# Mixture-of-experts feed-forward on one core: the second product (w2) rewritten from four passes of 28 steps to seven block products of 14 steps

### What does this kernel compute?

```python
def _L0_ffn_ref(x, gate_w, w1, w2, w3):
    ...
    E = 8
    TOP_K = 2
    D = 1024
    M = 3584
    ...
    x_rep_sort = jnp.take(x_flat, sort_idx // TOP_K, axis=0)
    group_sizes = jnp.bincount(idx_flat, length=E).astype(jnp.int32)
    h = jax.lax.ragged_dot(x_rep_sort, w1, group_sizes)
    h = jax.nn.silu(h) * jax.lax.ragged_dot(x_rep_sort, w3, group_sizes)
    out_sort = jax.lax.ragged_dot(h, w2, group_sizes)
    ...
x = x + _L0_xattn_ref(_layernorm(x, axis=-1), ctx_512, L0_xattn_W_k, L0_xattn_b_k, L0_xattn_ln_gamma, L0_xattn_ln_beta)
x = x + _L0_ffn_ref(_layernorm(x, axis=-1), L0_ffn_gate_w, L0_ffn_w1, L0_ffn_w2, L0_ffn_w3)
```

### Which lines change?

The second product is computed in the same seven-product way as the first. Its seven passes run over 14 steps (one for each pair) instead of four passes over 28: 98 steps in a slot instead of 112, each step with the same 12 matmul groups. The right operands are seven forms of the hidden block (four sums of blocks more in each pair, on VectorE), stored as seven blocks instead of four; the left operands are blocks of w2 and four sums of them. The sums of w2 are made during the first product: GpSimd issues for each pair a load of two 128 x 1024 pieces, VectorE makes four sums, and GpSimd stores them to a buffer in device memory (w2s). After each pass the results are added to running sums on VectorE (and some copies on ScalarE); after passes 1, 4, 5 and 6 a quarter of the output goes out, and after passes 0, 2 and 3 the next rows are transposed in. Raw buffers are three deep; split buffers stay two deep.

```diff
...
-STEPS = 4 * MT
-LOADS = (3 * MT // 2, MT // 2)
+STEPS = EP * PAIRS
...
+DEEP = 3
...
+EVENTS = 2 * EP + 1
...
+TURNS = {0: 1, 2: 2, 3: 3}
+BLOCK_IN = {0: 0, 1: 1, 3: 2, 4: 3}
+TAIL_IN = 3
...
 SLOTS = 2 * T // (2 * HALF) + E - 1
 META = 16
...
+def w2_buffer(t):
+
+    return t % DEEP if t < LATE or t % DEEP == 2 else DEEP + t % DEEP
+
+
+def h_buffer(t):
+
+    return t % DEEP if t < LATE else DEEP + t % DEEP
+
+
+def uses(buffer, t):
+
+    return sum(buffer(i) == buffer(t) for i in range(t)), sum(buffer(i) == buffer(t) for i in range(STEPS))
...
+        w2s = nc.dram_tensor("w2s", [PAIRS, 2, P, D], F32, kind="Internal").ap()
 
...
-        rawh = [[flat13[1][:, i * COLS:(i + 1) * COLS] for i in range(2)],
-                [part[:, i * COLS:(i + 1) * COLS] for i in range(2)]]
+        raw2 = [flat13[0][:, 0:HALF], flat13[0][:, HALF:2 * HALF], part[:, 2 * COLS:2 * COLS + HALF],
+                xg_0[:, 0:HALF], xg_0[:, HALF:2 * HALF]]
+        rawh = [flat13[1][:, i * COLS:(i + 1) * COLS] for i in range(DEEP)]
+        rawh += [w2v[:, 0:COLS], w2v[:, COLS:2 * COLS], part[:, 0:COLS]]
+
+        whole = [hid[:, d, :] for d in range(4)]
+        other = [w2v[:, 0:COLS], w2v[:, COLS:2 * COLS], part[:, 0:COLS], part[:, COLS:2 * COLS]]
+        stage = [w2v[:, 0:D], xg_0[:, :]]
...
+            def load_w2(e, t):
+
+                m, (stored, tile, half) = t % PAIRS, W_FORM[t // PAIRS]
+                b = w2_buffer(t)
+                cs = slice(half * HALF, (half + 1) * HALF)
+                if stored:
+                    sp.dma_start(raw2[b], w2s[m, tile, :, cs]).then_inc(s_raw2[b], 16)
+                else:
+                    sp.dma_start(raw2[b], w2v_in[bass.ds(e, 1), :, 2 * m + tile, cs].rearrange("e p d -> (e p) d")
+                                 ).then_inc(s_raw2[b], 16)
+
+            def load_h(t):
+
+                b = h_buffer(t)
+                sp.dma_start(rawh[b], hd[t % PAIRS, H_FORM[t // PAIRS]]).then_inc(s_rawh[b], 16)
+
+            def store_pair(s, i):
 
                 sp.wait_ge(s_hid, s * (PAIRS * 3) + i * 3 + 3)
-                sp.dma_start(hd[bass.ds(i * 4, 4)].rearrange("q p n -> p q n"), hid[:, :, :]).then_inc(s_hst, 16)
...
+            def split_done(s, t):
+
+                sp.wait_ge(s_w2lo, s * STEPS + t + 3)
+                sp.wait_ge(s_hlo, s * STEPS + t + 3)
...
-                        store_hidden(s, i)
-
+                        store_pair(s, i)
+
+                    sp.wait_ge(s_wlo, s * PRODUCTS + (PRODUCTS - EP))
+                    for t in range(2):
+                        load_w2(e, t)
+                    sp.wait_ge(s_wlo, s * PRODUCTS + PRODUCTS)
                     sp.wait_ge(s_hst, s * (PAIRS * 16) + PAIRS * 16)
-                    sp.wait_ge(s_wlo, s * PRODUCTS + (PRODUCTS - EP))
...
-                    store_hidden(s, PAIRS - 1)
-                    loads(e, s, 0, 1, MT // 2 - 1)
-                    sp.wait_ge(s_hst, s * (PAIRS * 16) + PAIRS * 16 + 16)
-                    for par in range(2):
-                        step(e, s, 0, MT // 2 - 1, par)
-                    for c in (1, 2):
-                        loads(e, s, c, 0, MT // 2)
-
...
+                    for t in range(DEEP, STEPS):
+                        if t < LATE or t % DEEP == 2 or t >= LATE + DEEP:
+                            split_done(s, t - DEEP)
+                        if t == LATE:
+                            sp.wait_ge(s_xt, s * 16 + 32)
+                        load_w2(e, t)
+                        if t == PAIRS - 1:
+                            sp.wait_ge(s_hst, s * (PAIRS * 16) + PAIRS * 16 + 16)
+                            sp.wait_ge(s_sst, s * (PAIRS * 16) + PAIRS * 16 + 16)
+                        if t == 2 * PAIRS - 1:
+                            sp.wait_ge(s_w2st, s * (PAIRS * 32) + PAIRS * 32)
+                        if t == LATE:
+                            sp.wait_ge(s_xv, s * 4 + 4)
+                        load_h(t)
+                        if t == LATE + DEEP - 1:
+                            load13(e_next, 0, 0)
+                        elif t == LATE + DEEP:
...
+            def results_out(s, p, cols):
+
+                if p == 0:
+                    for d in (0, 2):
+                        pass_done(s, p, d)
+                        act.wait_ge(s_hst, s * (PAIRS * 16) + PAIRS * 16 + 16)
+                        copy(in_sbuf(whole[d], cols), in_psum(pair[d], cols)).then_inc(s_acc[d], 1)
+                elif p == 5:
+                    for d in range(4):
+                        act.wait_ge(s_yv, s * 4 + d + 1)
+                        copy(in_sbuf(other[d], cols), in_psum(pair[d], cols)).then_inc(s_acc[d], 1)
...
+            def scaled_rows(s, p):
+
+                k = OUTS[p]
+                nh = HALVES_OUT[k][1]
+                act.wait_ge(s_wt, s + 1)
+                for j in (1, 3):
+                    act.wait_ge(s_yt, s * 20 + 5 * k + (j + 2 if k == 3 else 5) + 5)
+                    nc.scalar.activation(ys[k][j], pair[j][:, 0, :], ACT.Copy, scale=wt_s[:, j * 2 + nh:j * 2 + nh + 1]
+                                         ).then_inc(s_acc[j], 1)
...
+                def step(t):
+                    w2_hi(s, t)
+                    h_hi(s, t, cols)
+
+                next_quads(s, 0, -1)
+                for p in range(EP):
+                    block = BLOCK_IN.get(p)
+                    turned = base + 2 * (p - 1) + 3
+                    for n in range(2, PAIRS):
+                        step(p * PAIRS + n)
+                        if block is not None:
+                            for i in AFTER_HI.get(n, ()):
+                                rows_hi(s * 4 + 4 + block, block, i, steady, turned)
+                        if p == TAIL_IN:
+                            for i in AFTER_HI.get(n, ()):
+                                tail_hi(s + 1, i)
+                    if p < EP - 1:
+                        step((p + 1) * PAIRS)
+                        results_out(s, p, cols)
+                        step((p + 1) * PAIRS + 1)
...
+            def down_sum(s, i, n):
+
+                done = s * (PAIRS * 4) + i * 4
+                if n == 0:
+                    dve.wait_ge(s_w2ld, s * (PAIRS * 32) + i * 32 + 32)
+                    plus(a22, a21, a22).then_inc(s_w2sum, 1)
+                elif n == 1:
+                    dve.wait_ge(s_w2sum, done + 1)
+                    less(a21, a11, a21).then_inc(s_w2sum, 1)
+                elif n == 2:
+                    dve.wait_ge(s_w2sum, done + 2)
+                    less(a11, a22, a11).then_inc(s_w2sum, 1)
+                else:
+                    dve.wait_ge(s_w2sum, done + 3)
+                    less(a12, a12, a11).then_inc(s_w2sum, 1)
...
                 dve.wait_ge(s_v, g + 2)
+                if a == 0:
+                    dve.wait_ge(s_sst, pr * 16 + 16)
+                    down_sum(s, i, 0)
                 plus(in_sbuf(to[:, 3], cols), in_sbuf(v, cols), in_psum(b4, cols)).then_inc(s_c22, 1)
                 after(4)
-                if a == 1:
+                if a == 0:
...
+                else:
                     dve.wait_ge(s_c22, g + 1)
                     gate(3, 1)
...
+                else:
                     dve.wait_ge(s_c12, g + 2)
                     gate(1, 2)
+                    dve.wait_ge(s_hid, pr * 3 + 2)
+                    less(sil[:, 3, 0:cols], hid[:, 1, 0:cols], hid[:, 0, 0:cols]).then_inc(s_t, 1)
+                    dve.wait_ge(s_t, pr * 4 + 1)
+                    less(hid[:, 1, 0:cols], hid[:, 3, 0:cols], hid[:, 1, 0:cols]).then_inc(s_t, 1)
+                    less(sil[:, 1, 0:cols], hid[:, 3, 0:cols], sil[:, 3, 0:cols]).then_inc(s_t, 1)
                 product_done(s, i, a, 6)
                 dve.wait_ge(s_u2, g + 1)
                 plus(in_sbuf(to[:, 2], cols), in_sbuf(u2, cols), in_psum(b4, cols)).then_inc(s_c21, 1)
                 after(6)
-                if a == 1:
+                if a == 0:
+                    down_sum(s, i, 3)
+                else:
...
+            def results_out(s, p, cols):
+
+                base = s * EVENTS + 1
+                if p == 0:
+                    for d in (1, 3):
+                        pass_done(s, p, d)
+                        dve.wait_ge(s_hst, s * (PAIRS * 16) + PAIRS * 16 + 16)
+                        V.tensor_copy(in_sbuf(whole[d], cols), in_psum(pair[d], cols)).then_inc(s_acc[d], 1)
+                    return
+                for d in range(4):
+                    pass_done(s, p, d)
+                    if p == 1:
+                        dve.wait_ge(s_acc[d], base + 2)
+                        dve.wait_ge(s_sst, s * (PAIRS * 16) + PAIRS * 16 + 16)
+                        to, add = yT_of[d], whole[d]
+                    elif p == 2:
+                        dve.wait_ge(s_acc[d], base + 2)
+                        to, add = whole[d], whole[d]
+                    elif p == 3:
+                        dve.wait_ge(s_acc[d], base + 2 * 2 + 2)
+                        if d == 0:
```

(231 more changed lines are left out.)

237 lines of the change are left out of this document (63 added, 174 removed).

### Where does the old version spend its time?

How to read it: one execution, slowest core, us unless ns; L and a number is a source line. 1 busy time by engine, 2 the same in 40 slices (tenths; PEclk the granted TensorE clock), 3 DMA queues, 4 the chain that set the end, 5 groups by cost and what they waited for, 6 DMA issues and landing times.

```text
span 8156.0 us, 143302 instructions
## 1 busy us (share of the span) xinstructions
PE 7720.2 (95%) x47421; PEld 6898.2 (85%) x47422; DVE 4594.0 (56%) x7229; ACT 2989.2 (37%) x5051; POOL 593.5 (7%) x672
## 2 busy tenths in 40 slices
PE   8959999899999999899999999999999999999997
PEld 5538887788789999788779999888778999999997
DVE  6766655565555555555555555566555555555554
ACT  2323334333443334333443334333343333433343
POOL 2330001000100001000010001000010000000010
PEclk8969999999999999999999999999999999999999
DMA  3322236322652235422562225522463225622265
GB/s 114 115 85 79 84 129 202 114 84 85 202 159 74 73 121 183 122 84 82 165 193 74 79 86 182 158 79 83 132 201 100 77 79 163 190 73 74 78 186 160
DMA packets 606840, 979.17 MB, mean 120 GB/s; under 512 B 45152, under 2 KB 281072, under 8 KB 606576
## 3 DMA queue, kind: packets, MB, share of 16 engines
q1 hardware_dynamic: 571696, 902.21, 33.9%
q0 software_dynamic: 34880, 74.14, 4.1%
HBM read 783.93 MB, written 194.35 MB: 120 GB/s over the span
## 4 chain that ended last, share of the span: by engine, by line
PE 83%; DMA 4%; DVE 2%; issue 2%; ACT 1%; SPq 0%; POOL 0%; DVEq 0%; ACTq 0%; POOLq 0%
PE pair L1533 55%; PE pair L1566 28%; DMA raw<-hd 2%; DMA part<-hd 1%; DVE wl L1238 1%; ACT wh L1042 1%; PE pair L1614 1%; DVE hid L1384 0%; PE pair L1633 0%; SPq L978 0%; DMA raw<-in_L_ffn_w 0%; DVE xl L1238 0%; DVE part L1384 0%; DMA part<-x_rows,id_g 0%; POOL out_x L1744 0%
## 5 line engine op out<-in xcount | busy, mean ns | idle before, releaser
L1533 PE MATMUL pair<-xh,wh 128*128 128x264 f32 (+3 forms) x9408 | 2513.6, 321 | 102.6 <-issue 62.5
L1533 PE MATMUL pair<-xh,wl 128*128 128x264 f32 (+3 forms) x9408 | 2523.7, 323 | 0.0
L1533 PE MATMUL pair<-xl,wh 128*128 128x264 f32 (+3 forms) x9408 | 2513.6, 322 | 0.0
L1238 DVE TENSOR_TENSOR wl<-raw,wh 128x512 fp32r<-128x512 f32 x2019 | 1349.4, 693 | 1662.7 <-ACT wh L1042 1661.4
L1042 ACT ACTIVATE wh<-raw 128x512 fp32r<-128x512 f32 x2019 | 1215.2, 629 | 1895.9 <-PE pair L1566 1008.2
L1533 PEld LDWEIGHTS pair<-xh,wh 128*128 128x128 f32 x9408 | 1584.9, 190 | 232.7 <-issue 91.6
L1533 PEld LDWEIGHTS pair<-xh,wl 128*128 128x128 f32 x9408 | 1576.5, 189 | 127.6
L1533 PEld LDWEIGHTS pair<-xl,wh 128*128 128x128 f32 x9408 | 1572.9, 189 | 124.2
L1566 PE MATMUL pair<-wl,wh 128*128 128x264 f32 (+3 forms) x5376 | 1448.6, 324 | 0.0
L1566 PE MATMUL pair<-wh,wl 128*128 128x264 f32 (+3 forms) x5376 | 1448.2, 324 | 0.0
L1566 PE MATMUL pair<-wh 128*128 128x264 f32 (+3 forms) x5376 | 1242.5, 326 | 157.5 <-DVE wl L1238 110.3
(11 more groups left out here) (232 smaller groups left out, 4669.1 us busy)
## 6 DMA issues: line engine op xcount, KB each, us to landing
raw<-in_L_ffn_w SPq DMA_DIRECT2D x226, 1024.0 KB, 5.8
raw<-hd SPq DMA_DIRECT2D x672, 272.0 KB, 3.0
raw<-in_L_ffn_w SPq DMA_DIRECT2D x672, 256.0 KB, 2.6
hd<-hid SPq DMA_DIRECT2D x112, 1088.0 KB, 5.1
part<-hd SPq DMA_DIRECT2D x224, 272.0 KB, 3.1
w_last<-in_L_ffn_w SPq DMA_DIRECT2D x224, 256.0 KB, 2.7
xin<-in_x SPq DMA_DIRECT2D x8, 2048.0 KB, 11.0
out_x<-x SPq DMA_DIRECT2D x32, 512.0 KB, 3.0
```

The lines of the kernel that those rows point to most:

```text
L1238: return V.tensor_tensor(out, a, b, ALU.subtract)
L1533: mm = pe.matmul(to[:, c, 0:hi - lo], entry(w, e)[:, ks], x[:, e, k, lo:hi], start=begin and k == 0 and i == 0, stop=k == KH - 1 and i == ...
```

### How fast was the old version?

| what | value |
|---|---|
| time, median of 3 runs | 8146.84 us (8143.92 to 8157.28) |
| profiled execution | 8157.62 us, span 8156.0 us |
| TensorE matmul (PE) busy | 7720.2 us, 95% |
| TensorE weight load (PEld) busy | 6898.2 us, 85% |
| VectorE (DVE) busy | 4594.0 us, 56% |
| ScalarE (ACT) busy | 2989.2 us, 37% |
| GpSimd (POOL) busy | 593.5 us, 7% |
| DMA | 979.17 MB, 120 GB/s over the span |
| chain that ended last | 55% of the span in the matmuls of the first product (L1533), 28% in those of the second (L1566), 4% in DMA |
| granted TensorE clock, mean | 0.973 |

### What was predicted before the run?

The prediction took TensorE as the limit where the change acts, as long as VectorE and transfers keep up. Its terms, -312 - 80 + 100 + 50 + 30 = -212 us, gave about 7935 us, range 7840 to 8040.

### What happened to the run time?

The kernel now needs 3.2% less time.

The changed kernel takes 7894.74 us (median of 4 runs, 7890.05 to 7905.35) against 8149.23 us before (median of 4 runs, 8143.92 to 8157.28): 254 us less; the ratio is 0.968, 95% interval 0.9668 to 0.9692. The forecast was 7935 us, range 7840 to 8040.

What follows compares the result with a forecast made beforehand.

Steps and rivals of the forecast that it cites:

- fourteen of 112 matmul steps: Second product, each of 8 slots: removed steps come off the end nearly whole, 2.79 us a step, 312 us less.
- The third raw buffer: Second product: with three raw buffers loads are there at pass ends; 10 us of 26 us idle a slot returned, 80 us.
- Pass ends: Second product: three more a slot, each with sums out of PSUM and a turn of rows, about 4 us each, 100 us.
- Work put into the first product: First product: VectorE's added operations fit, but two tight places add waits, 50 us and 30 us.
- the first unit of a slot: First product: w2 sums, loaded only after the last scatter, delay a result TensorE needs; 7 us a slot, 50 us.
- waits of the next unit for the larger store of hidden blocks: First product: next unit waits for a 1.9 MB store instead of 1.1 MB; fraction of a us a pair, 30 us.
- The price of an operation: First product, VectorE: eight more operations a pair at 0.65 us each, 73 us a slot, 384 of 505.5 us, fitting.

### Why was the prediction right, and which of its terms was not?

**The main cause of the gain is that fourteen of 112 matmul steps are gone in each of eight slots, and TensorE was the limit there.** The prediction put 2.79 us a step on it, 312 us; it took that price from a slot with the fewest columns. TensorE's busy time in the second product fell from 2738.6 to 2430.3 us, 308.3 us. Its matmuls alone fell by 325 us, 2.9 us a step, and the transposes beside them took 17 us more. That such time comes off the end whole was shown by taking 16 steps a slot, with their loads and splits, out of the kernel before: it took 7788.08 us instead of 8154.8, 2.87 us a step, with TensorE's busy time in the second product 366 us lower and 162.5 us of idle time there against 165.0.

**The third raw buffer: 80 us said, 71 us seen, by a reading that was wrong.** A raw buffer holds a loaded operand until it has been split; with three instead of two a load can start one step earlier. The idle time inside passes fell from 82.7 to 11.5 us, 8.9 us a slot where the prediction gave 10. But it had read from the chain of waits that TensorE stood for some 10 us at one pass end. TensorE's own timeline there (start, length, and in brackets the idle time before, with what ended it) has it idle for 2.24 us; it worked on earlier steps while the load in the chain ran:

```profile
2136.49 0.39 PE L1566 MATMUL pair<-wh,wl 128*128 128x496 f32 x1
2139.11 1.23 PE L1566 MATMUL pair<-wh 128*128 128x496 f32 x4 [2.24 <-DVE wl L1238]
```

So the size of this term came out partly by luck. The idle time at the start of the second product did not change (43.0 and 42.2 us). In the seven-pass kernel the buffer is worth more than 71 us: with two raw buffers instead of three the changed kernel took 8004.17 us, ratio 0.9821 to the kernel before instead of 0.968, 115 us. The idle time that returned lay in the passes (62 us) and at the start of the second product (27 us); another 28 us are matmul time at a lower granted clock. With two buffers the change would still have gained 1.8%, so the buffer is not what makes it pay.

**Pass ends: 100 us said, 92 us seen, with another make-up.** A pass end is where the results leave PSUM and TensorE transposes results out or the next rows in. Idle time at pass ends went from 39.3 to 131.5 us. The prediction had three more ends a slot at about 4 us each. But the average end became dearer: it cost 1.2 us before (39.3 us over 32 ends) and costs 2.3 us now (131.5 over 56). One reason stands in the order of TensorE's work, first in the kernel before, then in the kernel after:

```profile
2119.80 1.03 PE L1614 MATMUL pair<-ident,xg 128*128 128x128 f32 x8
2120.67 1.15 PE L1614 MATMUL pair<-ident,raw 128*128 128x128 f32 x8
...
2122.62 1.97 PE L1633 MATMUL pair<-ident,sil 128*128 128x128 f32 x16
```

```profile
2235.45 1.97 PE L1771 MATMUL pair<-ident,sil 128*128 128x128 f32 x16 [2.09 <-DVE sil L1316]
2238.26 1.15 PE L1706 MATMUL pair<-wh 128*128 128x496 f32 x3 [0.84 <-DVE sil L1534]
```

Before, three ends of four transposed the next rows in (L1614) ahead of the results out (L1633), and the copies out of PSUM ran meanwhile: no wait for them is recorded there, and the fourth end, without rows, waited 0.9 us. After, an end does one or the other, so nothing covers the way out of PSUM: at the 32 ends that send results out the transposes wait 63.0 us for it, 2.0 us each, and the next pass 20.3 us for the scaled rows. The 24 ends that turn rows in cost the other 48 us, half of it at the eight where a slot's remaining rows come in as well. That way out is also longer at most ends, as VectorE now adds four results to running sums one after the other, where VectorE and ScalarE shared four plain copies before. All this is read from the traces; no run took pass ends away or changed their order, so how the rise divides between the two reasons stays open.

**Work put into the first product: the step that missed, 80 us said, 18 us seen.** The prediction gave 50 us to the first unit of a slot: there the first sum of w2 stands in VectorE's order ahead of a result that TensorE needs, and its operands are loaded only after the last scatter of the slot before, 17 us after that slot's last transposes. It gave 30 us to waits of the next unit for the larger store of hidden blocks, which this sum waits for too. Neither wait is there. VectorE's idle time ahead of this sum is 0.39 us on average over all 112 pairs and 0.64 us at most, and for 111 of them the profile names VectorE's own result before it as the last to come.

The whole first product grew by 17.8 us, from 4557.2 to 4575.1. Some 14 us of it are small waits in three places: the transposes at its end wait 13.1 us instead of 7.8, the first units of the four slots of at most 512 columns are followed by 11.0 us of idle time instead of 5.8, and in the two slots of 496 columns every second unit takes 18.86 us instead of 18.71. With the sums of blocks that the seven products need left out (no sums, no staging, no second store) these three are 7.8 and 6.4 us and 18.71 us, and the first product takes 4565.0 us; the kernel took 7881.32 us, 14 us less by its ratio, with intervals that overlap. So work ahead of a result that TensorE needs does cost something, but 1.3 us more at the first unit of four slots, where the prediction put 7 us on that of each of eight. Whether the sums or their transfers bring the small waits no run separates.

The first unit of a slot shows where the sizing went wrong. The timeline of GpSimd and VectorE in one slot, in the kernel after (start, length, engine, line, and the idle time before with its releaser; L1918 loads the two pieces of w2, L1316 and L1313 are VectorE's sums):

```profile
6003.81 0.19 POOL L1964 TENSOR_TENSOR ticks<-ticks 128x1 f32<-128x1 f32 x1 [5.94 <-DMA out_x<-tiny,nowhere]
...
6006.80 0.63 POOL L1918 DMA_DIRECT2D w2v<-in_L_ffn_w  x1 [0.54 <-issue]
6007.49 0.57 POOL L1918 DMA_DIRECT2D xg<-in_L_ffn_w  x1
...
6016.75 0.70 DVE L1316 TENSOR_TENSOR part<-part,pair 128x528 f32<-128x528 f32 x1 [1.10 <-PE pair L1673]
6017.85 0.69 DVE L1316 TENSOR_TENSOR xg<-w2v,xg 128x512 f32<-128x512 f32 x1 [0.39 <-DVE part L1316]
```

The last scatter was confirmed at 6003.81, 16.6 us after the last transposes of the slot before (5987.25), which is the 17 us of the prediction. But the sum of w2 comes up only at 6017.85, 30.6 us after the same transposes: the unit's matmuls begin 6.3 us after them, at 5993.6, and stop again from 5994.8 to 5999.4. That is ten us after the loads were issued, and a load of 512 KB takes 3.6 to 4.4 us (these two landed at 6010.58 and 6011.81). The sum waited 0.39 us, for VectorE's own result before it. The Trainium skill, "DMA: Bandwidth & Descriptors", section "Anatomy of one DMA — SWDGE (gpsimd) path", gives about 2.0 us plus the bytes at 436 GB/s, an estimate of 3.2 us for such a load; the 3.6 and 4.4 us of this trace are a little above it.

In the steady units the same holds for the store. The groups of VectorE over the first product of a slot, in the kernel after (count, busy us, mean ns, idle time before):

```profile
L1316 DVE TENSOR_TENSOR xg<-w2v,xg 128x512 f32<-128x512 f32 x13 | 9.0, 692 | 5.0 <-DVE part L1316 5.0
L1313 DVE TENSOR_TENSOR xg<-xg,w2v 128x512 f32<-128x512 f32 x13 | 8.9, 685 | 0.0
```

The first line is the operation that stands behind both waits, for the staged load and for the store. Its 5.0 us of idle time over 13 units are 0.39 us each, again VectorE's own result. The price of an operation was forecast well: 0.65 us each, 0.68 to 0.69 seen, 62.2 us more in a slot's steady units (373.18 against 310.96 us of some 505), which VectorE had free. The Trainium skill, "VectorE: DVE Perf Modes", section "The TRN2 errata — SBUF-src ops pay a fixed extra latency per instruction", gives (N + 151) / 0.96 ns for an fp32 add of two tensors, 691 ns at 512 columns; the trace agrees with 682 to 692 ns. TensorE's unit repeats as before in the slots wider than 496 columns (19.51, 20.72 and 21.05 us).

Together the terms read -308 (steps), -71 (load waits), +92 (pass ends), +18 (first product) and some 2 us of rest, -268 us between the two profiled spans (the medians are 254 us apart), where the prediction had -312, -80, +100 and +80, -212 us. The 62 us of the last term make the difference; what the others missed (4, 9, 8 and 2 us) nearly cancels, which is luck as far as the buffer and the pass ends go.

### What carries over to other kernels?

Where TensorE is the limit, a scheme with fewer block products pays its full matmul time, if the sums that it needs fit into the idle time of another engine and their transfers into a stage with bandwidth to spare: here 62 us of VectorE work a slot and nearly twice the DMA rate cost the first product 18 us of 4557. What such a scheme does pay for is more and shorter passes: each pass end leaves TensorE idle while results leave PSUM (2.3 us here, and 1.2 us before, when other transposes stood ahead of those that need the results). One raw buffer more was worth 115 us with seven short passes; what it would give to four long ones no run shows. A step in the chain of waits is not idle time of TensorE: read the idle time from its own timeline (2.24 us where the chain showed some 10). When a new wait is feared, count both of its sides from the same event: the loads could start 17 us after the last transposes, but the sum that needs them came 30.6 us after them.

### What did the runs show of the hardware?

DMA traffic beside the first product nearly doubled, and in the wider slots its matmuls did not slow down. Twenty-five units of one such slot, before and after (columns as in the windows above):

```profile
2433.20:2959.40 526.20, 526.20 (x4202) 526.20 (x4202) 296.52 (x449) 173.13 (x276) 6.98 (x13) 1.00 0.24 78
```

```profile
2379.20:2905.40 526.20, 526.20 (x4202) 526.20 (x4201) 359.10 (x552) 172.57 (x276) 42.68 (x82) 1.00 0.42 145
```

The same matmuls took 526.20 us at 78 GB/s and at 145 GB/s, at a granted clock of 1.00. In a slot of 496 columns, where a unit is shortest, 2268 matmuls took 505.5 us at 85 GB/s, 508.75 us at 162 GB/s, and 505.5 us at 86 GB/s with these sums and their transfers left out, also at 1.00; whether VectorE's order or the traffic costs those 3.25 us no run separates. The two stores of hidden blocks, issued one behind the other, landed 4.4 us (1088 KB) and 6.8 us (816 KB) after their issue, so the smaller one took longer; a store of 1088 KB alone took 5.1 us in the kernel before.
